# The end of a one-core transformer block: sums of expert outputs on VectorE alone in pairs of batches, and the tile outputs copied out of PSUM by VectorE

**Profiler page.** One profiled execution on the slowest core, in us unless ns is written; L12 is line 12 of the kernel. 1 busy time (PEld: TensorE's weight loads), 2 busy tenths in 40 slices (PEclk: granted clock), 3 DMA queues, 4 the chain that ended last, 5 costly groups with the idle time before them and its releaser, 6 DMA issues.

```text
span 465.4 us, 8732 instructions
## 1 busy us (share of the span) xinstructions
PE 419.2 (90%) x2453; PEld 364.9 (78%) x2453; DVE 284.5 (61%) x981; ACT 264.9 (57%) x759; POOL 292.7 (63%) x244
## 2 busy tenths in 40 slices
PE   4698889999989898999999999999979999999943
PEld 3587678889978787788878978778969999999832
DVE  3557685547776787866679567763646444444166
ACT  2536757677756657576656873536675555555210
POOL 1475677758755656778758885571656666666450
PEclk9989999999999998999999999999999999999985
DMA  8593089999930000100000222997686778776472
GB/s 246 199 332 90 9 265 348 337 339 341 338 117 23 1 23 2 47 26 14 27 11 13 93 71 65 326 278 233 104 169 122 125 123 162 120 120 76 61 262 86
DMA packets 53258, 66.85 MB, mean 144 GB/s; under 512 B 3548, under 2 KB 43356, under 8 KB 53212
## 3 DMA queue, kind: packets, MB, share of 16 engines
q1 hardware_dynamic: 44588, 54.56, 38.9%
q0 software_dynamic: 8624, 11.74, 14.9%
HBM read 29.62 MB, written 36.67 MB: 142 GB/s over the span
## 4 chain that ended last, share of the span: by engine, by line
PE 44%; DVE 22%; ACT 14%; issue 10%; DMA 6%; POOL 3%; SPq 1%; ACTq 0%; POOLq 0%; DVEq 0%
PE bank L755 7%; PE bank L780 7%; PE bank L716 5%; PE bank L648 4%; DMA sums<-out_of,ids 4%; ACT probs L1043 3%; PE bank L731 3%; PE bank L552 3%; ACT work L1023 3%; ACT probs L1041 2%; PE bank L591 2%; DVE bank L1331 2%; ACT work L1022 2%; DVE bank L1329 2%; PE bank L767 2%
## 5 line engine op out<-in xcount | busy, mean ns | idle before, releaser
L1821 POOL DMA_INDIRECT sums<-out_of,ids x47 | 73.6, 1566 | 40.9 <-ACT out_of L1196 36.6
L1780 POOL TENSOR_TENSOR probs<-probs,rsum 128x768 f32<-128x768 f32 x32 | 47.1, 1471 | 65.3 <-DVE rsum L1340 65.2
L648 PE MATMUL bank<-wo,oT 128*128 128x256 f32 x256 | 60.8, 380 | 0.0
L755 PE MATMUL bank<-w_all,xT 128*128 x282 | 57.0, 337 | 3.1 <-DVE xT L1545 2.6
L648 PEld LDWEIGHTS bank<-wo,oT 128*128 128x128 f32 x256 | 46.6, 190 | 5.5
L552 PE MATMUL bank<-hT,wq 128*128 128x256 f32 x360 | 49.9, 288 | 0.2 <-DVE work L1314 0.2
L780 PE MATMUL bank<-w_all,aT 88*128 x188 | 48.3, 379 | 0.0
L755 PEld LDWEIGHTS bank<-w_all,xT 128*128 128x128 f32 x282 | 44.4, 188 | 4.5 <-issue 4.4
L552 PEld LDWEIGHTS bank<-hT,wq 128*128 128x128 f32 x360 | 45.2, 191 | 1.8 <-issue 0.7
L1763 POOL TENSOR_TENSOR qT<-work 128x512 f32<-128x512 f32 x32 | 44.5, 1390 | 2.5
L1758 POOL TENSOR_TENSOR work<-work,sinT 128x512 f32<-128x512 f32 x32 | 43.5, 1360 | 1.4 <-ACT work L1023 1.4
(11 more groups left out here) (219 smaller groups left out, 976.6 us busy)
## 6 DMA issues: line engine op xcount, KB each, us to landing
x_rows<-blank SPq DMA_DIRECT2D x4, 4968.0 KB, 36.9
x_of_tile<-x_rows SPq DMA_DIRECT2D x47, 138.0 KB, 2.6
sums<-blank SPq DMA_DIRECT2D x3, 1152.0 KB, 8.0
summed<-sums SPq DMA_DIRECT2D x6, 512.0 KB, 6.3
raw<-gate_up_dram SPq DMA_DIRECT2D x5, 512.0 KB, 16.1
staged<-gate_up_dram SPq DMA_DIRECT2D x5, 512.0 KB, 11.5
raw<-wq_dram SPq DMA_DIRECT2D x4, 512.0 KB, 6.8
wo<-wo_dram SPq DMA_DIRECT2D x4, 512.0 KB, 8.5
```

Source lines behind the costliest of these rows:

```text
L648: mm = nc.tensor.matmul(y_ps[:, t, :], oT[:, j, t * P:(t + 1) * P], wo[:, 2 * p + j, :], start=(p == 0 and j == 0 and t == 0), stop=(p == ...
L755: mm = nc.tensor.matmul(gu_ps[t % 2], xT[:, t % 2, xsel, kc, :], w_gu[:, e, ws, kc, :, :].rearrange("p e g n -> p (e g) n"), start=(k == 0 ...
L1780: nc.gpsimd.tensor_tensor(e, e, by, ALU.mult).then_inc(norm_ok, 1)
L1821: nc.gpsimd.indirect_dma_start(sums_d[t % SUMS][:, :], bass.IndirectOffsetOnAxis(ids[:, t % IDS:t % IDS + 1], 0), out_of[:, t % 4, :], Non ...
```

**Starting point.**

- time, median of 3: 468.85 us (468.76 to 469.08)
- the profiled execution's own time: 467.48 us
- its span: 465.4 us
- mean granted clock of PE: 0.977
- PE busy: 419.2 us (90%)
- DVE busy: 284.5 us (61%)
- ACT busy: 264.9 us (57%)
- POOL busy: 292.7 us (63%)

**Reference program.**

```python
h = layernorm(x) * (1 + ca) + sa
x = x + ga * attention(h)                      # 4 batches of 256 tokens, hidden 256, 16 heads
h = layernorm(x) * (1 + cb) + sb
# FFN on 1024 tokens:
shared = silu_and_mul(h @ gate_up.T) @ down.T * sigmoid(h @ sgate.T)      # inner size 704
coef, ids = top_k(softmax(h @ gate_w.T), 4)    # 16 experts, inner size 176
sparse = sum over chosen experts e of coef_e * (silu_and_mul(h @ w13_e.T) @ w2_e.T)
x = x + gb * (shared + sparse)
```

**Patch.** The copy of a tile's output out of PSUM goes from ACT to DVE, after `expert_act` in an iteration. After the loop DVE does all products up to s = 11 ahead of the sums. POOL's share of the sums is dropped; DVE adds, gates and finishes batches 0 and 1 as one operand of 128x1024, and then adds the sums of batches 2 and 3. Batches 0 and 1 are stored in one DMA.

```diff
@@ sync
-            sp.wait_ge(x2_ok, 1)
-            sp.dma_start(out_v[:, 1], xs[:, 1]).then_inc(out_ok, 16)
-            sp.wait_ge(x2_by_pool, 1)
-            sp.dma_start(out_v[:, 0], xs[:, 0]).then_inc(out_ok, 16)
-            for b in (2, 3):
-                sp.wait_ge(x2_ok, b)
+            sp.wait_ge(end_step, SUMS + 1)
+            sp.dma_start(out_v[:, 0:2], xs[:, 0:2]).then_inc(out_ok, 16)
+            for n, b in enumerate(LATE_BATCHES):
+                sp.wait_ge(x2_ok, n + 1)
                 sp.dma_start(out_v[:, b], xs[:, b]).then_inc(out_ok, 16)
@@ scalar
                 act_of_out(i)
-                if i > 0:
-                    expert_out(i - 1)
                 for piece in pieces_in_tile(i + 1):
                     split_hi(piece)
-            silu_of(8)
-            expert_out(TILES - 1)
-            for s in range(EARLY + 1, STEPS):
+            for s in range(EARLY, STEPS):
                 silu_of(s)
@@ vector
+            def expert_out(t):
+                dve.wait_ge(yt_ok, t + 1)
+                if t < 4:
+                    dve.wait_ge(shared_in[t // 2], 16)
+                else:
+                    dve.wait_ge(sum_in[(t - 4) % SUMS], 16 * ((t - 4) // SUMS + 1))
+                nc.vector.tensor_copy(out_of[:, t % 4, :], yt_ps[t % 2]).then_inc(out_of_ok, 1)
...
                 if i + 1 < TILES:
                     expert_act(i + 1)
+                if i > 0:
+                    expert_out(i - 1)
                 for piece in pieces_in_tile(i):
                     split_lo(piece)
-            for s in range(EARLY, STEPS - 1):
+            product(EARLY)
+            expert_out(TILES - 1)
+            for s in range(EARLY + 1, STEPS):
                 product(s)
-            dve.wait_ge(summed_in[0], 16 * SUMS)
-            for s in range(1, SUMS):
-                nc.vector.tensor_tensor(summed[:, 0, 1], summed[:, 0, 1], summed[:, s, 1], ALU.add).then_inc(end_step, 1)
-                dve.wait_ge(end_step, s)
-            nc.vector.tensor_tensor(summed[:, 0, 1], summed[:, 0, 1], gb[:, 1, :].unsqueeze(1).to_broadcast([P, NT, HID]), ALU.mult).then_inc(end_step, 1)
-            dve.wait_ge(end_step, SUMS)
-            nc.vector.tensor_tensor(xs[:, 1], summed[:, 0, 1], xs[:, 1], ALU.add).then_inc(x2_ok, 1)
-            product(STEPS - 1)
-            dve.wait_ge(summed_in[1], 16 * SUMS)
-            for s in range(1, SUMS):
-                nc.vector.tensor_tensor(summed[:, 0, 2:4], summed[:, 0, 2:4], summed[:, s, 2:4], ALU.add).then_inc(end_step, 1)
-                dve.wait_ge(end_step, SUMS + s)
+            for half in range(2):
+                two = slice(2 * half, 2 * half + 2)
+                dve.wait_ge(summed_in[half], 16 * SUMS)
+                for s in range(1, SUMS):
+                    nc.vector.tensor_tensor(summed[:, 0, two], summed[:, 0, two], summed[:, s, two], ALU.add).then_inc(end_step, 1)
+                    dve.wait_ge(end_step, (SUMS + 1) * half + s)
+                if half == 0:
+                    nc.vector.tensor_tensor(summed[:, 0, two], summed[:, 0, two], gb[:, two, :].unsqueeze(2).to_broadcast([P, 2, NT, HID]), ALU.mult).then_inc(end_step, 1)
+                    dve.wait_ge(end_step, SUMS)
+                    nc.vector.tensor_tensor(xs[:, two], summed[:, 0, two], xs[:, two], ALU.add).then_inc(end_step, 1)
             for b in LATE_BATCHES:
                 late_out(b)
@@ gpsimd
-            pool.wait_ge(summed_in[0], 16 * SUMS)
-            for s in range(1, SUMS):
-                nc.gpsimd.tensor_tensor(summed[:, 0, 0], summed[:, 0, 0], summed[:, s, 0], ALU.add).then_inc(pool_step, 1)
-                pool.wait_ge(pool_step, s)
-            nc.gpsimd.tensor_tensor(summed[:, 0, 0], summed[:, 0, 0], gb[:, 0, :].unsqueeze(1).to_broadcast([P, NT, HID]), ALU.mult).then_inc(pool_step, 1)
-            pool.wait_ge(pool_step, SUMS)
-            nc.gpsimd.tensor_tensor(xs[:, 0], summed[:, 0, 0], xs[:, 0], ALU.add).then_inc(x2_by_pool, 1)
```

More of the change, by code:

```diff
@@ L271, in build @@
         summed_in = [sem(f"summed_in{half}") for half in range(2)]
-        end_step, pool_step, x2_ok, x2_by_pool, out_ok = (sem(n) for n in ("end_step", "pool_step", "x2_ok", "x2_by_pool", "out_ok"))
+        end_step, x2_ok, out_ok = (sem(n) for n in ("end_step", "x2_ok", "out_ok"))
         wq_v = wq_d.rearrange("(c p) n -> p c n", p=P)
@@ L520, in _ @@
                                  sums_d[s][half * HALF:(half + 1) * HALF, :].rearrange("(b p t) n -> p b t n", p=P, t=NT)).then_inc(summed_in[half], 16)
-            sp.wait_ge(x2_ok, 1)
-            sp.dma_start(out_v[:, 1], xs[:, 1]).then_inc(out_ok, 16)
-            sp.wait_ge(x2_by_pool, 1)
-            sp.dma_start(out_v[:, 0], xs[:, 0]).then_inc(out_ok, 16)
-            for b in (2, 3):
-                sp.wait_ge(x2_ok, b)
+            sp.wait_ge(end_step, SUMS + 1)
+            sp.dma_start(out_v[:, 0:2], xs[:, 0:2]).then_inc(out_ok, 16)
+            for n, b in enumerate(LATE_BATCHES):
+                sp.wait_ge(x2_ok, n + 1)
                 sp.dma_start(out_v[:, b], xs[:, b]).then_inc(out_ok, 16)
-            sp.wait_ge(out_ok, 16 * BATCH)
+            sp.wait_ge(out_ok, 16 * (BATCH - 1))
         @block.tensor
@@ L1188, in act_of_out @@
                 nc.scalar.activation(aT[0:HALF_INNER, t % 2], at_ps[t % 2][0:HALF_INNER], ACT.Copy).then_inc(at_out, 1)
[L1190 to L1196, removed]
             for b in range(BATCH):
```

**After the run.** New time over old: 0.993, so faster.

| | before | after |
|---|---|---|
| time, median of 14 runs | 469.12 us | 465.94 us |
| lowest to highest | 467.25 to 472.6 | 463.18 to 468.58 |
| ratio | | 0.993, 95% interval 0.9905 to 0.9954 |
| profiled execution, own time and span | 467.48, 465.4 us | 466.67, 464.7 us |

The kernel became 3.3 us faster (469.12 x 0.007); the interval is 2.2 to 4.5 us. The two profiled executions differ by only 0.8 us, so most of this study compares stretches inside the traces. Single runs of one kernel lie over 5 us apart.

A forecast was written before the change was run, and what follows sets the result against it. The prediction took DVE to bound the kernel's end and PE the tile loop. Its terms, -2.8 us at the end and +0.9 us in the early tiles, summed to -1.9 us: 466.9 us, range 465.4 to 469.0.

The forecast's parts named there:

- the mechanism at the end: Kernel's end: without POOL's overlap and with the product first, DVE's last operation comes at 460.0 instead of 462.76, 2.8 us less.
- the term for the tile loop: Early tiles of the loop: the copy on DVE delays the next xT, taken as 0.9 us more.
- beside POOL a 128x512 operation takes 1.63 us, alone 0.69: Kernel's end, DVE: 128x512 takes 1.63 us beside POOL, 0.69 alone; after the change nothing of POOL overlaps.
- six operations of 128x1024 at about 1.25 us, 7.5 us: Kernel's end, DVE after the product: six 128x1024 operations with their gaps take 7.5 us, to 455.4.
- the product can start when ACT's last silu ends, and PE's product then lies under the sums: Kernel's end: DVE's product starts at 447.17, takes 0.7 us, to 447.9; PE's last down product lies under DVE's sums.
- there the copy sits ahead of the split and pushes the next xT back; I take 0.9 us for it: Early tiles, where DVE also splits weights and PE already waits 2.6 us for xT: the copy adds 0.9 us.
- The feared way to a slower kernel: Tile loop: copy delays xT ten times 0.4 us, 4 us more against 2.8 less, 470.1 us; slower by over 0.2%: 0.11.

**Why the prediction came out as it did.**

The kernel became faster by 3.3 us, ratio 0.993 (0.9905 to 0.9954); 1.9 us was forecast. The time, 465.94 us, lies in the stated range, 465.4 to 469.0. The direction and the mechanism at the end held, and the term for the tile loop was mis-sized.

**Main cause of the measured gain: the end, 3.0 us.** From the last tile's down matmul to DVE's last operation it took 28.21 us before and 25.25 us after. With the end alone changed (the last product ahead of the sums, all sums on DVE in pairs of batches) and the copy left on ACT the kernel took 465.91 us against 468.97, ratio 0.9941 (0.9911 to 0.9971): the same as the whole change.

**Step "beside POOL a 128x512 operation takes 1.63 us, alone 0.69": right, and tested.** With POOL's share left out and nothing else of DVE's work changed, the three operations that had taken 1.63 us each took about 0.69, and the 64x512 product 0.68 instead of 1.74 us. While both engines worked they finished one operation each per 1.67 us, as if taking turns. The Trainium skill, "SBUF — State Buffer", section "SBUF: two separate sides", calls the port pair that the two engines share an exclusive lock, held for a whole instruction, also by a DVE operation with two SBUF inputs against a GpSimd operation that reads SBUF. By that rule the trace agrees: DVE's first sum, started 0.05 us ahead of POOL's, took 0.69 us, and each of its later operations up to the product (1.63 to 1.74 us) ended 0.55 us after one of POOL's had ended, at 449.26 against 448.71 and at 454.26 against 453.71, for example. So DVE alone does two batches in 5.0 us, where DVE and POOL side by side took 5.7 us for DVE's one and 6.8 us for POOL's (446.95 to 453.71). No run had POOL work alone, so what DVE costs POOL is not shown.

**Step "six operations of 128x1024 at about 1.25 us, 7.5 us": right.** They took 7.4 us (450.17 to 457.59). The Trainium skill, "VectorE: DVE Perf Modes", in its section on the TRN2 errata, gives (N + 151) / 0.96 ns for an fp32 `tensor_tensor`, which makes 1224 ns for N = 1024; the trace has 1.22 to 1.24 us.

**Step "the product can start when ACT's last silu ends, and PE's product then lies under the sums": right.** The product began 0.03 us after the silu. PE's last eight matmuls took 1.99 us instead of 3.78, and DVE waited for none of them. With the product moved alone and POOL kept, the end was 1.2 us shorter; with all sums on DVE and the product kept late, 1.5 us shorter. Together they gave 3.0 us. Neither half alone shows in the whole time (ratios 0.9978, 0.9949 to 1.0007, and 0.9993, 0.9963 to 1.0023), so this split rests on the traces. Predicted was 2.8 us for both; the 0.2 us more are shorter gaps, 0.64 us instead of 0.73 from the silu's end to the first sum and 7.4 instead of 7.5 for the six operations.

**Step "there the copy sits ahead of the split and pushes the next xT back; I take 0.9 us for it": the step that failed.** With the copy moved alone the kernel took 469.40 us against 468.97, ratio 1.0017 (0.9985 to 1.0049), which doesn't exclude 0.9 us. The whole change and the new end alone differ by 0.03 us in their medians, which with single runs over 5 us apart doesn't exclude it either. The traces are sharper. PE's wait for xT near 338 us did grow, from 1.27 to 1.56 us, but at the next wait, near 350 us, nothing was left of it: from the first expert matmul to the end of that wait it took 28.9 us before (320.54 to 349.47), 29.0 with the change (321.06 to 350.04), 29.0 with the copy alone (320.45 to 349.47) and 28.9 with the copy on ACT and the new end (322.12 to 351.04). There PE waits for a tile's rows to arrive by DMA and then for their xT, and DVE has idled ahead of that xT in either case, 2.54 us in the kernel before and 2.23 us in the changed one, by the traces for an earlier tile's output to be added to `sums` (timeline, kernel before and then changed kernel; DVE's operation on this xT follows 0.16 us later):

```profile
348.75 0.15 DVE L1539 COPY ids<-x_of_tile 128x1 int32<-128x1 int32 x1 [2.54 <-DMA sums<-out_of,ids]
```

```profile
349.32 0.15 DVE L1525 COPY ids<-x_of_tile 128x1 int32<-128x1 int32 x1 [2.23 <-DMA sums<-out_of,ids]
```

That idle time is more than the 0.42 us that the copy costs, and takes it up. So by the traces the term is 0.1 us, not 0.9; with that the sum would have been 2.7 us. The feared way to a slower kernel, the copy delaying xT by 0.4 us in ten tiles, didn't come either: in the trace with the copy moved alone PE waits for xT twice, 2.7 us in all, as it did before (twice, 2.6 us).

**The longer loop in the trace of the changed kernel is not the copy's.** From the first expert matmul to the last tile's down matmul it was 114.0 us before and 115.9 after. Over the seven traces it falls into two groups, by PE's granted clock from 350 to 360 us. The clock from 176 to 188 us, in the attention, goes the other way:

| kernel | clock, 176 to 188 us | clock, 350 to 360 us | loop us |
|---|---|---|---|
| before | 0.86 | 1.00 | 114.0 |
| before, POOL's share left out | 0.86 | 1.00 | 114.2 |
| before, product first | 0.86 | 1.00 | 113.8 |
| DVE alone, product late (copy on ACT) | 1.00 | 0.83 | 115.6 |
| new end, copy on ACT | 1.00 | 0.83 | 115.8 |
| before, copy on DVE | 1.00 | 0.87 | 115.8 |
| changed kernel | 1.00 | 0.84 | 115.9 |

The long group holds two kernels with the copy on ACT and two with it on DVE. In each, PE had just waited about 2 us, as it had in the kernel before: 0.61 + 1.33 us there, 0.72 + 1.25 in the changed kernel. The longest such wait, 0.87 + 1.29 us with POOL's share left out, brought no dip. Two of the long ones, those with the copy on ACT, give every engine the same instructions as the kernel before up to the end of the loop, so the dip doesn't need the copy. And a trace dips at 350 us exactly where it did not dip near 180 us, after a wait of PE of 1.85 us that all seven have. The first copy comes only after 320 us and nothing ahead of it differs, so in all seven the clock near 180 us already told whether the loop would dip. What decides between the two stays open, and with one trace of each kernel, whether the dip in the loop comes more often with the copy isn't shown. This also explains why the profiled executions differ by 0.8 us and the medians by 3.2: 3.0 us less at the end, 1.8 us more in the loop, and a loop that starts 0.5 us later.

**What to carry to other kernels.**

Before splitting elementwise work with two SBUF inputs between DVE and POOL, compare the duration of one DVE operation beside POOL with one alone: here POOL's half made DVE's half cost more than DVE needs for both. At a kernel's end, give an operation that another engine waits for (here the product for PE) its place ahead of longer work that nobody waits for. Moving a copy from one engine with slack to another, in a loop that PE fills, gave nothing here; and where a kernel's single traces scatter by 2 us, compare a stretch between two fixed instructions rather than the span.

**What the runs showed of the hardware.**

PE's last eight matmuls of 64x256 took 1.99 us when they followed 0.28 us after PE's other work, and 3.78 us after 5 to 7 us of idling. The windows of those stretches give the granted clock, kernel before and then changed kernel:

```profile
454.30:458.20 3.90, 3.78 (x8) 2.50 (x8) 2.32 (x3) 0.00 (x0) 0.00 (x0) 0.50 0.20 69
```

```profile
450.30:452.30 2.00, 1.99 (x8) 1.42 (x8) 1.97 (x2) 0.00 (x0) 0.00 (x0) 1.00 0.98 373
```

0.50 is the lower of the two levels, 1.2 GHz, and 1.00 the upper, 2.4 GHz. After only 2.53 us of idling, with POOL's share left out, they took 3.57 us. The late start of the product thus cost more than its own delay. An estimate from these rows: with 1.99 us from 454.31 on, PE would have ended at 456.30, before DVE's sums at 456.66, and DVE's wait of 1.54 us would not have been there.

In the loop the same drop shows at 350 us: with the copy alone on DVE, six gate and up matmuls took 2.12 us after a wait, and 1.21 us in the next tile (timeline, PE alone):

```profile
349.47 2.12 PE L755 MATMUL bank<-w_all,xT 128*128 x6 [1.18 <-DVE xT L1533]
...
353.23 1.21 PE L755 MATMUL bank<-w_all,xT 128*128 x6
```

The scatter of 5 us and more between runs may also come in part from ahead of the loop: the first expert matmul of the seven traces starts between 320.45 and 325.84 us, though no line ahead of it was changed.
